# Experts' gate products before their up products, and next tokens ahead of weight piece four

### What is the reference?

```python
xin = h[topk_ids]                                            # 16 x 256 x 256
up = jnp.einsum('ecd,efd->ecf', xin, up_w) + up_b[:, None, :]
g = jnp.einsum('ecd,efd->ecf', xin, gw) + gb[:, None, :]
eo = jax.nn.silu(g) * up
eo = jnp.einsum('ecf,edf->ecd', eo, down_w) + down_b[:, None, :]
flat = (eo * topk_score[..., None]).reshape(-1, Dm)
out = jnp.zeros_like(h).at[topk_ids.reshape(-1)].add(flat)
```

### What was edited?

The gate product of a unit is issued ahead of its up product. Both still have two banks each (UPS = 2, and the bank's number counts units over all experts, which with 8 units an expert gives the same bank). Each product still waits for the consumer of the bank two units before. On ScalarE and VectorE the split of the next expert's tokens stands ahead of weight piece 4 in place of behind it.

```diff
+        UPS = 2
...
             def up_gate(e, ft):
                 k, n = e % 2, e * FT + ft
-                for m, (ps, done, taken) in enumerate(((ups, u_done, h_ready), (gps, g_done, s_ready))):
-                    if n >= 2:
-                        pe.wait_ge(taken, n - 1)
+                for m, ps, done, taken, turn in ((1, gps, g_done, s_ready, 2), (0, ups, u_done, h_ready, UPS)):
+                    if n >= turn:
+                        pe.wait_ge(taken, n - turn + 1)
                     for kc in range(KC):
                         at = m * KC * F + kc * F + ft * P
                         for i, (w, x) in enumerate(TERMS):
-                            last = nc.tensor.matmul(ps[ft % 2][:, :], wt[k][:, w, at:at + P], xgT[k][:, x, kc * CAP:(kc + 1) * CAP],
+                            last = nc.tensor.matmul(ps[n % turn][:, :], wt[k][:, w, at:at + P], xgT[k][:, x, kc * CAP:(kc + 1) * CAP],
...
                     weights_high(e + 1, 3)
+                    tokens_high(e + 1)
                     weights_high(e + 1, 4)
-                    tokens_high(e + 1)
                     weights_high(e + 1, 5)
...
                     weights_low(e + 1, 3)
+                    tokens_low(e + 1)
                     weights_low(e + 1, 4)
-                    tokens_low(e + 1)
                     weights_low(e + 1, 5)
```

More of the change, by code:

```diff
@@ L1408, in run_experts @@
         gps = [ctx.enter_context(nc.psum_tensor(f"gps{i}", [P, CAP], F32)) for i in range(2)]
-        ups = [ctx.enter_context(nc.psum_tensor(f"ups{i}", [P, CAP], F32)) for i in range(2)]
+        ups = [ctx.enter_context(nc.psum_tensor(f"ups{i}", [P, CAP], F32)) for i in range(UPS)]
         ops = [ctx.enter_context(nc.psum_tensor(f"ops{i}", [P, D], F32)) for i in range(2)]
@@ L1572, in hidden @@
                     dve.wait_ge(h_low, n // 2 - 1)
-                nc.vector.scalar_tensor_tensor(out=full[:, ft // 2 % 2, units(ft)], in0=ups[ft % 2][:, :], scalar=bT[:, 0, n:n + 1], in1=sil[:, ft % 2, :],
+                nc.vector.scalar_tensor_tensor(out=full[:, ft // 2 % 2, units(ft)], in0=ups[n % UPS][:, :], scalar=bT[:, 0, n:n + 1], in1=sil[:, ft % 2, :],
                                                op0=ALU.add, op1=ALU.mult).then_inc(h_ready, 1)
```

### What did one profiled run look like?

The page is one execution under the profiler, slowest core; times in us unless marked ns, Lnnn a source line. Parts: engine busy times, 40 slices in busy tenths (PEclk is TensorE's granted clock), DMA queues, the critical chain, the costliest instruction groups (busy, mean ns, idle before and its releaser), DMA issues. The chain is left out here.

```text
span 767.3 us, 10983 instructions
## 1 busy us (share of the span) xinstructions
PE 625.4 (82%) x3533; PEld 472.8 (62%) x3533; DVE 608.2 (79%) x2418; ACT 351.8 (46%) x570; POOL 106.4 (14%) x112
## 2 busy tenths in 40 slices
PE   5598888656666037888999889999999999999994
PEld 4374433312222013565565559999999999999994
DVE  7589999999998889694778627777778888878872
ACT  5652564313223046654110006666666666666651
POOL 3000000000000000100000012333333333333321
PEclk9877999979878568999999999999999999999998
DMA  7333224051000080204400016556666666666311
GB/s 270 64 47 72 39 55 56 14 82 28 13 0 0 0 346 19 56 1 117 179 15 27 15 43 220 201 200 208 208 213 213 213 215 214 212 214 216 87 20 22
DMA packets 65992, 85.06 MB, mean 111 GB/s; under 512 B 42670, under 2 KB 55086, under 8 KB 59406
## 3 DMA queue, kind: packets, MB, share of 16 engines
q1 hardware_dynamic: 59790, 75.70, 30.6%
q0 software_dynamic: 6144, 8.65, 5.9%
HBM read 70.63 MB, written 13.71 MB: 110 GB/s over the span
## 5 line engine op out<-in xcount | busy, mean ns | idle before, releaser
L1479 PE MATMUL ups<-xgT,wt 128*128 128x256 f32 x768 | 117.4, 289 | 4.8 <-PEq L1122 1.7
L1533 ACT ACTIVATE silE<-gps,bT 128x256 f32<-128x256 f32 x128 | 60.8, 475 | 113.8 <-PE gps L1479 113.8
L1479 PE MATMUL gps<-xgT,wt 128*128 128x256 f32 x768 | 112.8, 283 | 0.0
L1479 PEld LDWEIGHTS ups<-xgT,wt 128*128 128x128 f32 x768 | 100.4, 191 | 13.0 <-DVE hidden_full L1573 5.1
L1479 PEld LDWEIGHTS gps<-xgT,wt 128*128 128x128 f32 x768 | 101.2, 192 | 0.0
L1486 PE MATMUL ops<-wt,hidE 128*128 128x256 f32 x768 | 98.3, 284 | 0.3 <-DVE hidE L1578 0.3
L1573 DVE SCALAR_TENSOR_TENSOR hidden_full<-ups,bT,silE 128x256 f32<-128x256 f32 x128 | 61.6, 481 | 42.5 <-ACT silE L1533 39.8
L1486 PEld LDWEIGHTS ops<-wt,hidE 128*128 128x128 f32 x768 | 93.9, 190 | 0.5 <-DVE hidE L1578 0.5
L1454 POOL DMA_INDIRECT out_x<-sout,ids x32 | 59.9, 1873 | 200.2 <-DVE sout L1593 195.3
L472 DVE TENSOR_TENSOR_SCAN rows<-upper,entry_ring,dist 128x33 f32<-128x33 f32 x286 | 80.0, 280 | 6.4 <-DMA dist<-distances 1.2
L1560 DVE TENSOR_TENSOR wt<-wn,wt 128x1024 fp32r<-128x1024 f32 x48 | 58.0, 1221 | 10.7 <-ACT wt L1522 10.7
(11 more groups left out here) (294 smaller groups left out, 1052.3 us busy)
## 6 DMA issues: line engine op xcount, KB each, us to landing
wn<-w_experts SPq DMA_DIRECT2D x27, 1024.0 KB, 7.2
raw<-w_experts SPq DMA_DIRECT2D x21, 1024.0 KB, 7.4
distances<-root SPq DMA_DIRECT2D x32, 128.0 KB, 2.4
dist<-distances SPq DMA_DIRECT2D x16, 256.0 KB, 4.6
X<-x SPq DMA_DIRECT2D x4, 512.0 KB, 6.8
C<-in_C SPq DMA_DIRECT2D x1, 2048.0 KB, 13.8
token_rows<-wn SPq DMA_DIRECT2D x1, 2048.0 KB, 8.2
out_x<-sout SPq DMA_DIRECT2D x8, 256.0 KB, 2.1
```

What stands on the lines that cost most here:

```text
L1479: last = nc.tensor.matmul(ps[ft % 2][:, :], wt[k][:, w, at:at + P], xgT[k][:, x, kc * CAP:(kc + 1) * CAP], start=(kc == 0 and i == 0), sto ...
L1533: nc.scalar.activation(sil[:, ft % 2, :], gps[ft % 2][:, :], ACT.Silu, bias=bT[:, 1, n:n + 1]).then_inc(s_ready, 1)
```

### What were the times without the change?

| what | value |
|---|---|
| measured time, median | 766.84 us |
| the profiled execution: its own time, its span | 769.03 us, 767.3 us |
| PE busy / DVE busy / ACT busy | 625.4 / 608.2 / 351.8 us |
| PE, 489 to 511 us (a stretch of 22 us) | 21.82 us busy, granted clock 1.00 |
| one silu (L1533), one hidden product (L1573) | 475 ns, 481 ns |
| one piece of weights, high (L1522), low (L1560) | 1050 ns, 1221 ns |
| one low part of a hidden pair (L1578) | 683 ns |
| first weight load of the second and of the last expert | at 478.80 us, at 738.61 us (14 experts apart) |

### Faster or slower?

Run time went down by 1.7%.

The changed kernel takes 754.46 us (median of 4 runs, 754.06 to 756.44); the kernel before took 766.68 us beside it (median of 4, 766.52 to 766.95). The ratio is 0.9834, with a 95% interval of 0.9815 to 0.9853. The profiled execution of the changed kernel took 754.06 us, its span is 752.3 us. In the changed kernel the gate and up products are line 1480, the down products 1487, the transposes of the tokens 1469, silu 1534, hidden_full 1574, the tokens' low part 1566 and the weights' low part 1561.

A forecast was written before the change was run, and what follows sets the result against it. The prediction took TensorE to set the expert stage's pace, so only its gaps count: 7.8 us (up bank) + 4.2 (boundary) + 0.5 (end) = 12.5; 766.8 - 12.5 = 754.3 us, range 752.8 to 757.5.

The forecast's parts named there:

- The up bank: Expert stage: unit 6's up product waits for hidden_full; four groups instead of two before rewrite removes 0.52 us per expert, 7.8 us.
- The boundary between experts: Each expert's first weight load waits for VectorE's low part of the next tokens; moving it one piece earlier saves 4.2 us.
- the microsecond to spare: The tokens' low part, come earlier, may wait for the transposes, but with about a microsecond to spare.
- 0.5 at the end: Last expert: 0.4 us from the last hidden low part coming earlier, plus 0.1 us in its products.
- The other side: VectorE or ScalarE, behind later up products, stalls TensorE over 0.9 us per expert; time about 768.5 us; chance of slower 0.03.
- 16 us of VectorE work per expert: Expert stage: VectorE's some 16 us, overlaps included, against a period falling from 18.6 to about 17.8, should just not limit.

### Why was the prediction right, and which part of it was not?

**The main cause.** The gate product ahead of the up product lets silu run beside the up product. That does two things at once: the up bank is free when TensorE returns to it, and VectorE's fixed list of work ends earlier in every expert. With the gate order changed alone the expert stage took 293.33 us, with the whole change 293.28, and before 307.07. So the gate order alone gives 13.74 of the 13.79 us that the stage gained. The whole kernel took 757.13 us with it, a ratio of 0.9836 to the kernel before on the same chip, against 0.9834 for the whole change.

**The up bank: right.** The prediction said that between a gate product's end and the next write of its unit's up bank would lie four groups of 0.72 us in place of two, and that the 0.52 us per expert would go. After the change the 16 groups (8 gate and 8 up products) took 11.51 us in place of 12.04 and no weight load waited. The distance is the reason: with the up product first and a third bank for it, which also puts four groups there, the groups took 11.50 us too.

**The boundary between experts: right that the wait would go, wrong about what it takes.** At an expert's end TensorE waited for VectorE's low part of the next tokens. The prediction put the end of this wait down to moving the tokens' split ahead of a weight piece. In the changed kernel the low part does end 1.25 us before it is wanted, and ScalarE waits 1.1 us per expert for the transposes ahead of it, with about the microsecond to spare that was forecast. But the move wasn't needed. With the gate first and the tokens in their old place the low part ended 0.40 us before it was wanted, and nothing waited. With the tokens moved and the up product first the stage gained 5.02 us, so the two parts, 13.74 and 5.02, do not add up to the 13.79 of both. The step that failed is that it took the two waits as independent; both hang on when VectorE gets through its list. In the timeline of the kernel before (L1560 is a weight piece's low part, L1565 the tokens', L1573 hidden_full, L1533 silu, L1486 the down products) it shows for either wait:

```profile
590.16 0.76 PEld L1479 LDWEIGHTS ups<-xgT,wt 128*128 128x128 f32 x6 [0.32 <-DVE xgT L1565]
...
605.51 2.94 PEld L1486 LDWEIGHTS ops<-wt,hidE 128*128 128x128 f32 x24
...
607.97 0.68 DVE L1565 TENSOR_TENSOR xgT<-trE,xgT 128x512 fp32r<-128x512 f32 x1
...
616.22 1.23 DVE L1560 TENSOR_TENSOR wt<-wn,wt 128x1024 fp32r<-128x1024 f32 x1 [0.46 <-ACT wt L1522]
...
616.36 0.48 ACT L1533 ACTIVATE silE<-gps,bT 128x256 f32<-128x256 f32 x1 [0.17 <-PE gps L1479]
...
617.36 0.48 DVE L1573 SCALAR_TENSOR_TENSOR hidden_full<-ups,bT,silE 128x256 f32<-128x256 f32 x1
```

The silu of unit 4 was done at 616.84, but VectorE was on a weight piece until 617.45, and the hidden product that frees the up bank followed behind it and ended at 617.84; TensorE's up product started at 617.89. The tokens' low part ended at 608.65, 18.49 us after the expert's first load (590.16), where a period without waits is 17.7. TensorE's stalls and the late silu held VectorE back in each expert: with a third up bank, which takes the stalls away but leaves silu late, the low part ended 17.97 us after the first load, and with the gate first 17.28. The Trainium skill says in "TensorE: Matmul & The Clock Gate", section "Architectural detail: the array is 16× 32×32, not 1× 128×128", that VectorE's queue is strictly first in, first out. The trace agrees: with the gate first alone the high part of the tokens was done at 619.12 us (618.52 + 0.60), and the low part started only at 620.00, as the second of the two weight pieces listed ahead of it was ending (617.73 + 2.35 = 620.08).

**The sum: mis-sized by a tenth.** The prediction had 12.5 us for the stage: 7.8 for the up bank, 4.2 for the boundary, 0.5 at the end. The traces give 13.8. Fourteen periods gave 12.21 (259.81 - 247.60). The first expert gave 0.94: 18.57 us from load to load, then 17.63. The last gave 0.64: 28.69 us from its first load to the end, then 28.05. The term that was most too small is the boundary. It was read from the idle column of the weight loads, 0.28 us each. From the last block of down products to the next expert's first load it was 3.20 us (605.51 to 608.71), and it is 2.87 now (597.59 to 600.46), so one boundary cost 0.33, and 15 of them 5.0 us in place of 4.2. The up bank gave 15 times 0.53, 8.0 in place of 7.8. For the up bank the prediction had taken the distance from group to group; for the boundary it had not.

**The time itself.** Forecast were 754.3 us, measured 754.46, a gain of 12.2 us. That it lies so near is partly chance. The stage gained 13.8 us in the profiled executions, 1.3 more than the sum. The profiled execution of the kernel before took 769.03 us, 2.1 more than the slowest of its four runs beside the change, and the stages ahead of the experts, which have the same code in all these kernels, ended up to 4.0 us apart in the five profiled executions. Where the difference between 13.8 and 12.2 arose is not shown.

**The other side.** The feared outcome, VectorE or ScalarE stalling TensorE once per expert by more than 0.9 us, did not come. VectorE is busy for 212.36 of 247.60 us, and the tokens are ready 1.25 us early. The prediction's 16 us of VectorE work per expert counted overlaps; 15.2 us (212.36 / 14) is what the engine was busy.

### What carries over to other kernels?

When two products feed one elementwise step and one of them goes through a longer chain, issue that one first: here the order alone gave what a third bank gave (0.53 us per expert) and 0.34 us more. Count waits by the distance from start to start of equal groups, against a stretch that runs without waits, and not by the idle column. And when a change has two parts, do not add their gains unseen where both end at the same engine's fixed list (here 13.74 and 5.02 us alone, 13.79 together); find out when that engine reaches the awaited item with each part alone.

### What did the runs show that was not expected?

TensorE's matmul records hid most of the loss here: in the 259.81 us of 14 experts before the change the matmuls are shown busy for 257.05 us, an idle time of 2.76 us, and yet 12.21 us were to be had; the weight loads show 249.79 us. The Trainium skill says in "Perfetto Trace Analysis", section "Identifying the Most-Contended Engine", that the matmuls' busy share is no good measure of how close TensorE is to its limit, and that the weight loads' busy share (beside the useful work done per time) is to be used instead. The trace agrees: the weight loads were idle for 10.0 us where 12.21 were gained. Even they show less than the whole.

The experts' first weight load came at 457.98 (up product first, three banks), 459.02 (the whole change), 460.15 (tokens ahead alone), 460.23 (before) and 461.97 us (gate first alone), though the code ahead of it is the same. The granted clock differs between the two outermost executions in several stretches. One of them is from 350 to 375 us; these are the windows of the kernel with the gate first alone and of the kernel with three banks:

```profile
350.00:375.00 25.00, 22.89 (x71) 12.37 (x69) 11.63 (x56) 6.82 (x10) 0.00 (x0) 0.86 0.63 216
```

```profile
350.00:375.00 25.00, 22.95 (x76) 12.51 (x77) 15.83 (x75) 6.90 (x10) 0.00 (x0) 1.00 0.63 216
```

A mean of 0.86 is a stretch partly at the lower of the two levels (1.2 GHz) and partly at the upper (2.4 GHz). In the kernels before, after and with the tokens ahead alone it was 1.00 there. Why the one execution had less is open, and so is the spread as a whole.
